# Rounds of the node stages of a graph network: seven strict turns, or neighbouring rounds in flight together

## The edit

Each round is cut into parts (`update`, `scale`, `finish` on VectorE; `deviation`, `normalise`, `take_tables`, `take_turned` on ScalarE; `turn_sums`, `turn_nodes`, `multiply` on TensorE), and each engine's program interleaves the parts of neighbouring rounds. `taken` is signalled as soon as VectorE has read the sums. The work buffers (`stats`, `mv`, `std`, `tab`, `tab_t`, `hT`, `b`) have two halves, used in turn, and the stores count on one semaphore for each half.

Some wide passes are replaced. In stage 1 the product with `dinv9` and the two additions of h's shares become seven narrow products and seven narrow multiply-adds, with the factor of each block as a scalar. In stage 4 the product with 1/degree and the share of `b_msg` become narrow ones in the same way, and `b_self` is added by a matmul with a row of ones. In stage 0 the product of h with `dinv` goes into the scale and bias of the activation. In stage 2 the copies out of PSUM go to ScalarE, three blocks at a time. In stage 3 the attention's denominators are made for 14 and then for the other 35 blocks at the start, instead of in each round. GpSimd zeroes `acc`, one round's columns at a time, once they have been turned.

The core of the diff; the loops that it replaces stand above, in the kernel before, and most removed lines are left out.

```diff
+        rounds = sh.node_rounds
+        width = 136 if layer == 2 else D
+        a = sb("a", [P, 2, NB, D])
+        stats = sb("stats", [P, 2, NB, 6])
+        mv = sb("mv", [P, 2, NB, 2])
+        std = sb("std", [P, 2, NB])
         kept = layer in (0, 3)
...
         to = sb("to", [P, NB, 4]) if layer == 2 else None
...
+        hT = sb("hT", [P, 2, NB, P]) if layer in (2, 4) else None
...
+        if layer == 0:
+            rs_h = sb("rs_h", [P, rounds * NB])
+            sf_h = sb("sf_h", [P, rounds * NB])
+        if layer == 1:
+            own = sb("own", [P, sh.blocks])
...
+            ends_turned = [sem(f"ends_turned{i}") for i in range(2)]
+            m_taken = sem("m_taken")
+            em_ready = sem("em_ready")
+            sc = sb("sc", [P, sh.blocks, 8])
+            em = sb("em", [P, sh.blocks, 4])
+            rest = sb("rest", [P, sh.blocks])
+            pd = [psum(f"pd{i}", [512]) for i in range(2)]
+            early = 2 * NB
+            halves = ((0, early), (early, sh.blocks))
...
+            b = sb("b", [P, 2, NB, D])
+            ones_row = sb("ones_row", [1, P])
...
+                def turn_sums(r):
+                    if r >= rounds:
+                        return
                     if r:
                         pe.wait_ge(taken, START + r)
...
+                    last.then_inc(turned, 1)
+                def turn_ends(i):
+                    at, end = halves[i]
+                    for n in range(at, end):
+                        last = nc.tensor.transpose(pd[i][:, (n - at) * 8:(n - at) * 8 + 8],
+                                                   att.both[:, n * P:(n + 1) * P], core.ident[0:2 * H, 0:2 * H])
+                    last.then_inc(ends_turned[i], 1)
+                def turn_nodes(r):
+                    if layer == 2:
+                        pe.wait_ge(h_ready, START + r + 1)
+                    else:
+                        pe.wait_ge(again_ready, START + r + 1)
+                    if r:
+                        pe.wait_ge(hT_ready, START + r)
+                    for b_ in range(NB):
+                        h_b = core.h[:, r * NB + b_, :] if layer == 2 else again[:, r % 2, b_, :]
+                        last = nc.tensor.transpose(ph[:, b_, :], h_b, core.ident[:, :])
+                    last.then_inc(h_turned, 1)
+                def multiply(r):
+                    pe.wait_ge(hT_ready, START + r + 1)
+                    if layer == 2:
+                        if r:
+                            pe.wait_ge(tab_taken, START + r)
                         for b_ in range(NB):
...
+                            last = nc.tensor.matmul(pw2[:, b_ // 3, (b_ % 3) * 136:(b_ % 3) * 136 + 136],
+                                                    hT[:, r % 2, b_, :], w.att[:, :], start=True, stop=True)
+                    else:
+                        if r:
+                            pe.wait_ge(taken, START + r)
+                        pe.wait_ge(consts_ready, START + 1)
                         for b_ in range(NB):
...
+                            nc.tensor.matmul(pw[:, b_, :], hT[:, r % 2, b_, :], w.self_[:, :], start=True, stop=False)
+                            last = nc.tensor.matmul(pw[:, b_, :], ones_row[:, :], w.rows[0:1, 0, :], start=False, stop=True)
+                    last.then_inc(product, 1)
+                if layer == 3:
+                    turn_ends(0)
+                    turn_sums(0)
+                    turn_ends(1)
+                    for r in range(1, rounds):
+                        turn_sums(r)
+                elif layer == 1:
+                    for r in range(rounds):
+                        turn_sums(r)
+                elif layer == 2:
+                    turn_sums(0)
+                    turn_sums(1)
+                    for r in range(rounds):
+                        turn_nodes(r)
+                        turn_sums(r + 2)
+                        multiply(r)
+                else:
+                    for r in range(rounds):
+                        turn_nodes(r)
+                        turn_sums(r)
+                        multiply(r)
+        if 0 < layer < 4:
+            @block.gpsimd
+            def _(pool):
+                for r in range(rounds):
+                    end = (r + 1) * NB * P if r < rounds - 1 else sh.cols
+                    pool.wait_ge(turned, START + r + 1)
+                    nc.gpsimd.memset(core.acc[:, r * NB * P:end], 0.0)
         @block.scalar
         def _(act):
             def h_again(r):
...
+                if x_from is None or r >= rounds:
                     return
                 act.wait_ge(x_loaded[r], loads_of(r) * DMA)
                 if r >= 2 and layer == 1:
@@ -1944,132 +2004,212 @@
                                                 scale=core.rstd[:, n:n + 1], bias=core.shift[:, n:n + 1])
                 last.then_inc(again_ready, 1)
...
+            def take_turned(r):
+                if r >= rounds or layer not in (2, 4):
+                    return
+                act.wait_ge(h_turned, START + r + 1)
+                if r >= 2:
+                    act.wait_ge(product, START + r - 1)
+                nc.scalar.copy(hT[:, r % 2, :, :], ph[:, 0:NB, :]).then_inc(hT_ready, 1)
+            def deviation(r):
+                if r >= rounds:
+                    return
                 act.wait_ge(var_ready, START + r + 1)
...
+                if r >= 2:
+                    act.wait_ge(scale_ready, START + r - 1)
+                nc.scalar.activation(std[:, r % 2, :], mv[:, r % 2, :, 1], ACT.Sqrt, bias=core.eps[:, :]).then_inc(std_ready, 1)
+            def take_tables(r):
+                if layer != 2 or r < 0:
+                    return
+                act.wait_ge(product, START + r + 1)
+                if r >= 2:
+                    act.wait_ge(stored[r % 2], START + (r // 2) * DMA)
+                    act.wait_ge(split_ready, START + r - 1)
+                for at in range(0, NB, 3):
+                    k = min(3, NB - at)
+                    last = nc.scalar.copy(tab[:, r % 2, at:at + k, :],
+                                          pw2[:, at // 3, 0:k * 136].rearrange("p (b c) -> p b c", c=136))
+                last.then_inc(tab_taken, 1)
+            def normalise(r):
                 act.wait_ge(scale_ready, START + r + 1)
...
+                if layer == 1 and r >= 2:
+                    act.wait_ge(stored[r % 2], START + (r // 2) * DMA)
+                if layer == 4 and r >= 2:
+                    act.wait_ge(done, START + r - 1)
                 for b_ in range(NB):
...
+                    n = r * NB + b_
+                    rs, sf = rstd[:, n:n + 1], shift[:, n:n + 1]
+                    xin = core.x[:, n, :]
                     if layer == 4:
...
+                        last = nc.scalar.activation(a[:, r % 2, b_, :], b[:, r % 2, b_, :], ACT.Identity, scale=rs, bias=sf)
+                    elif layer == 1:
+                        nc.scalar.activation(tab[:, r % 2, b_, 0:32], xin[:, 0:32], ACT.Relu, scale=rs, bias=sf)
+                        last = nc.scalar.activation(tab[:, r % 2, b_, 32:128].rearrange("p (i u) -> p u i", i=3),
                                                     xin[:, 32:128].rearrange("p (u i) -> p u i", i=3),
                                                     ACT.Relu, scale=rs, bias=sf)
+                    elif layer == 0:
+                        last = nc.scalar.activation(core.h[:, n, :], xin, ACT.Relu, scale=rs_h[:, n:n + 1], bias=sf_h[:, n:n + 1])
                     else:
...
+                        last = nc.scalar.activation(core.h[:, n, :], xin, ACT.Relu, scale=rs, bias=sf)
                 last.then_inc(h_ready, 1)
+            if layer == 3:
+                for i, (at, end) in enumerate(halves):
+                    act.wait_ge(m_taken, START + i + 1)
+                    nc.scalar.activation(em[:, at:end, :], sc[:, at:end, 4:8], ACT.Exp, scale=-1.0).then_inc(em_ready, 1)
+            h_again(0)
+            if layer == 4:
+                take_turned(0)
+            h_again(1)
+            deviation(0)
+            for r in range(rounds):
+                if layer == 4:
+                    take_turned(r + 1)
+                h_again(r + 2)
+                deviation(r + 1)
+                normalise(r)
+                take_tables(r - 1)
                 if layer == 2:
...
+                    take_turned(r)
+            take_tables(rounds - 1)
         @block.vector
         def _(dve):
...
+            link = Chain(dve, chain)
+            def row(i):
+                return w.rows[:, i:i + 1, :].broadcast_to([P, NB, D])
+            def col(t, r, b_):
+                return t[:, r * NB + b_:r * NB + b_ + 1]
+            def ends(i):
+                at, end = halves[i]
+                dve.wait_ge(ends_turned[i], START + 1)
+                nc.vector.tensor_copy(sc[:, at:end, :], pd[i][:, 0:(end - at) * 8].rearrange("p (n c) -> p n c", c=8)).then_inc(m_taken, 1)
```

(159 more changed lines are left out.)

142 lines of the change are left out of this document (4 added, 138 removed).

## The program it belongs to

```python
h = jnp.maximum(_layernorm(x, axis=-1), 0.0)
x = x + _L0_gnn_ref(h, edge_index)     # h + relu(0.9 * agg + 0.1 * h), agg: normalised sum over edges and self loops
h = jnp.maximum(_layernorm(x, axis=-1), 0.0)
x = x + _L1_gnn_ref(h, edge_index, edge_attr_9, w0, w1, w2, w3, w4)      # tensor products, summed
h = jnp.maximum(_layernorm(x, axis=-1), 0.0)
x = x + _L2_gnn_ref(h, edge_index, edge_attr_64, W_node, W_edge, a)      # attention with 4 heads
h = jnp.maximum(_layernorm(x, axis=-1), 0.0)
x = x + _L3_gnn_ref(h, edge_index, W_self, b_self, W_msg, b_msg, ln_gamma, ln_beta)
# _L3: combined = h @ W_self + b_self + (segment_sum(h[src]) @ W_msg + degree * b_msg) / max(degree, 1)
#      relu(layernorm(combined) * ln_gamma + ln_beta)
```

## Where the time went without the edit

| what | value |
|---|---|
| time, median of 3 | 6360.49 us (6359.95 to 6365.24) |
| the profiled execution | 6383.91 us, span 6382.1 us |
| instructions | 95,341 |
| TensorE busy in the span | 4234.5 us, 66% |
| VectorE busy in the span | 2645.2 us, 41% |
| ScalarE busy in the span | 2329.8 us, 37% |
| GpSimd busy in the span | 4149.6 us, 65% |

### Its profile

The page is one execution under the profiler, slowest core; times in us unless marked ns, Lnnn a source line. Parts: engine busy times, 40 slices in busy tenths (PEclk is TensorE's granted clock), DMA queues, the critical chain, the costliest instruction groups (busy, mean ns, idle before and its releaser), DMA issues. The chain is left out here.

```text
span 6382.1 us, 95341 instructions
## 1 busy us (share of the span) xinstructions
PE 4234.5 (66%) x26942; PEld 3602.4 (56%) x26942; DVE 2645.2 (41%) x8481; ACT 2329.8 (37%) x5406; POOL 4149.6 (65%) x4064
## 2 busy tenths in 40 slices
PE   3179995366666566666653777777776777459982
PEld 3147663365566555556653666666666666346662
DVE  4798664311211111111125555555555555442224
ACT  0135554211111111111113666666666666421002
POOL 0067773477777777777743777777777777257760
PEclk7579997677777777777765677677667767579996
DMA  3024443122222222222211333333333333145541
GB/s 58 26 92 157 160 160 102 48 53 53 53 53 53 53 52 53 53 52 53 53 38 46 76 77 80 81 80 81 81 81 74 79 81 80 43 163 177 177 134 32
DMA packets 363836, 510.13 MB, mean 80 GB/s; under 512 B 200192, under 2 KB 258774, under 8 KB 352657
## 3 DMA queue, kind: packets, MB, share of 16 engines
q0 software_dynamic: 129536, 268.78, 16.7%
q1 hardware_dynamic: 234137, 239.31, 12.1%
HBM read 416.50 MB, written 91.05 MB: 80 GB/s over the span
## 5 line engine op out<-in xcount | busy, mean ns | idle before, releaser
L2386 POOL DMA_INDIRECT rows_l<-table,idx_l x1568 | 1619.9, 1033 | 634.7 <-issue 477.4
L2744 POOL DMA_INDIRECT rows_l<-table,idx_l x1568 | 1560.9, 996 | 638.3 <-issue 476.4
L2522 PE MATMUL ps_l<-hoty_l,rows_l 128*128 128x144 f32 x3136 | 714.9, 411 | 783.2 <-issue 357.2
L1475 POOL DMA_INDIRECT rows_l<-table,row_idx x896 | 948.6, 1059 | 302.3 <-issue 271.7
L2522 PEld LDWEIGHTS ps_l<-hoty_l,rows_l 128*128 128x128 f32 x3136 | 658.5, 294 | 817.5 <-issue 620.0
L3030 PE MATMUL p_sum_l<-wrow_l,hot_l 128*128 128x136 f32 x3136 | 699.6, 393 | 241.1 <-ACT hot_l L3115 238.1
L3030 PEld LDWEIGHTS p_sum_l<-wrow_l,hot_l 128*128 128x128 f32 x3136 | 639.8, 292 | 307.9 <-issue 182.8
L2470 DVE TENSOR_TENSOR acc<-acc,pw_l 128x128 f32 x196 | 56.5, 289 | 1681.8 <-PE pw_l L2546 1675.5
L2408 ACT COPY agg_l<-ps_l 128x432 f32<-128x432 f32 (+1 forms) x588 | 280.6, 479 | 1270.3 <-PE ps_l L2522 1269.4
L2535 PE MATMUL pm_l<-w_mix,agg_l 128*128 128x128 f32 x3528 | 526.5, 314 | 0.0
L2535 PEld LDWEIGHTS pm_l<-w_mix,agg_l 128*128 128x128 f32 x3528 | 516.6, 232 | 2.6
(11 more groups left out here) (552 smaller groups left out, 6851.4 us busy)
## 6 DMA issues: line engine op xcount, KB each, us to landing
rows_l<-table,idx_l POOLq DMA_INDIRECT x3136
e_l<-in_edge_attr SPq DMA_DIRECT2D x196, 256.0 KB, 2.7
counts_table<-x_nodes SPq DMA_DIRECT2D x22, 1568.0 KB, 5.6
x_nodes<-counts_table SPq DMA_DIRECT2D x22, 1568.0 KB
counts_table<-h_nodes SPq DMA_DIRECT2D x21, 1568.0 KB
h_nodes<-counts_table SPq DMA_DIRECT2D x21, 1568.0 KB
rows_l<-table,row_idx POOLq DMA_INDIRECT x896
raw_l<-in_edge_attr SPq DMA_DIRECT2D x49, 144.0 KB
```

What stands on the lines that cost most here:

```text
L1475: pool.indirect_dma_start(out=rows[:, slot, j, :], out_offset=None, in_=table, in_offset=bass.IndirectOffsetOnAxis(ap=what[:, j:j + 1], ax ...
L2386: pool.indirect_dma_start(out=rows[:, u, j, :], out_offset=None, in_=table, in_offset=bass.IndirectOffsetOnAxis(ap=idx[:, u, j:j + 1], axi ...
L2522: last = nc.tensor.matmul(ps[n][:, at:at + Y * RANGE], rows[:, u, t, :], hoty[:, s, t, :, :].rearrange("p c d -> p (c d)"), start=True, st ...
L2744: pool.indirect_dma_start(out=rows[:, u, j, :], out_offset=None, in_=table, in_offset=bass.IndirectOffsetOnAxis(ap=idx[:, u, j:j + 1], axi ...
```

## Timing with the edit

The edit saved 3.0% of the run time.

The changed kernel takes 6171.82 us (median of 8; 6163.71 to 6187.62), against 6364.14 us for the kernel before in the same runs: a ratio of 0.9695 (95% interval 0.9681 to 0.9708), 192 us less. The forecast was 6118 us with 6085 to 6160: faster, as forecast, but 54 us short of it.

The account below looks back on a forecast made before the run. Bound: the serial round, no engine near full. Overlap was to cut the node stages from 593 to 341 us, saving 252, less 10 for lost overlap: 6360 - 242 = 6118 us, 8 times in 10 between 6085 and 6160.

Parts of the forecast that it names:

- the serial round: In the five node stages, 593 us together: rounds run one after another, no engine near full; the last stage repeats every 20.9 us.
- stage 4 at 11.5 us a round, 102 us in all: Last node stage: VectorE about 72 us, TensorE about 65, handing over to each other; 22 us for head and tail.
- The bias by a matmul with a row of ones: In stage 4: the bias products raise TensorE from 50 us busy to about 65.
- orders that make an engine wait for a later round: All node stages: fixed engine order loses some overlap; 10 us taken off together with GpSimd and VectorE writing memory together.
- Stage 2 at TensorE's 49 us, 68 in all: Third node stage: TensorE's 49 us rules, narrow copies go to ScalarE; 68 us with head and tail, from 138.
- Stages 0, 1 and 3: Node stages of 58, 132 and 97 us: overlapped rounds bring them to 36, 75 and 60 us.
- The heads and tails of 0 and 3: Stages 0 and 3: first load and first round, last round and last store, added to the busiest engine's time.
- 6.4 MB of stores in stage 3: Stage 3: these must leave during the stage, so 60 us although VectorE needs about 37.
- one wide pass fewer: Stage 1: VectorE saves one wide pass and the 5.39 us zeroing, coming to about ScalarE's 55 us; stage 75 us.
- The forecast's loss from GpSimd and VectorE writing memory together: Where both engines write memory together some overlap is lost; 10 us taken off jointly with waits from fixed engine order.

## Afterwards

### Why the prediction was wrong in size and right in direction

**The direction and the main cause.** The forecast said that no engine was near full in the node stages, and that the serial round was the bound. That was right, and is the main cause of the measured 192 us. With every new operation kept but the rounds put strictly one after another, the kernel took 6362.4 us, 0.9977 of the kernel before. The node stages then took 569.5 us, against 386.3 with the rounds overlapped and 584.0 before: 183 of the 198 us won there are overlap (measured on the new operations), 14.5 the net of the lighter passes, the moved copies, the zeroing on GpSimd and the dearer bias. VectorE's busy time in these stages fell only from 264.6 to 212.0 us.

**The step that failed: stage 4 at 11.5 us a round, 102 us in all.** It took 141.1 us, its round 17.6. The step took VectorE as the busiest engine, at 72 us, and added a little for handovers; VectorE's time was nearly right (73.7 us). Two parts of the step were wrong.

- The size of a term. The bias by a matmul with a row of ones was put at 15 us of TensorE for the stage, 0.15 us for each of its 98 instructions; those of W_self had taken 0.19 on average in the kernel before. TensorE rose from 50.3 to 96.6 us, by 46. A weight tile of 1 row between tiles of 128 rows makes both dear: 0.36 us for each instruction at that level, of the old kind as of the new. With full-height weights filled with 1/128 the same number of matmuls ran at 0.21 us, TensorE was busy 55.0 us and the kernel took 6140.8 us; with the 1-row product kept but nothing accumulated it stayed at 6175.8. In the set-up of the changed kernel, 1-row tiles one after another take 0.21 us too. So it is the alternation, and neither the accumulation, nor the count, nor the 1-row tile by itself. The Trainium skill, page "TensorE: Matmul & The Clock Gate", section "Step-by-step: what each phase is for", says of the weight load that "row count K doesn't matter here", and that a weight load is pulled ahead of running matmuls where the row groups don't conflict or the background buffer takes it. On the time of a load the trace agrees at both heights: two loads take 0.50 us in the alternating stream, whether of 1 row or of 128. On the pulling ahead it agrees for 128 rows throughout, where the loads follow one another without a pause; where the heights alternate, each new pair begins 0.22 us after the last load has ended, and there the measurement decides.
- The bound. I added a handover to the busiest engine's time. In truth the fixed order of ScalarE's program closed a chain over three engines: products 9.9 us, addition, mean and variance, root, normalising and copy 7.6 us, together the 17.5 us of a round, with VectorE idle for 6.34 us of it. It takes both parts to lose the 30 us: with the bias back on VectorE the stage took 107.7 us, and with only the copy of the turned h put ahead of the root it took 111.5, the 1-row products still there. Either repair leaves the stage 6 to 10 us above the 102; what holds that rest was not tested. The prediction named orders that make an engine wait for a later round as a risk and took 10 us off the saving for all stages, a round number without a sum behind it; this order alone, with the dear products in its chain, cost three times that.

**Stage 2 at TensorE's 49 us, 68 in all: the bound was wrong.** It took 83.2 us. TensorE was not the bound: it was busy for only 38.4, with a granted clock of 0.71 of full speed instead of 0.54. The timeline shows one round's closed chain: ScalarE normalises, TensorE turns these nodes and only then the sums of a later round, VectorE adds and takes the moments, ScalarE takes the root and normalises again.

```profile
3223.51 2.80 ACT L2057 ACTIVATE h_nodes<-x_nodes,shift_n,rstd_n 128x128 f32<-128x128 f32 x7
...
3226.36 1.75 PE L1938 MATMUL ph_n<-ident,h_nodes 128*128 128x128 f32 x7 [3.81 <-ACT h_nodes L2057]
...
3227.91 1.70 PE L1919 MATMUL pt_n<-ident,acc 128*128 128x128 f32 x7
...
3229.64 1.09 DVE L2127 TENSOR_TENSOR x_nodes<-x_nodes,pt_n 128x896 f32<-128x896 f32 x1 [1.53 <-PE pt_n L1919]
...
3230.99 1.45 DVE L1815 BATCH_NORM_STATS2 stats_n<-x_nodes 128x6 f32<-128x128 f32 x7 [0.26 <-DVE x_nodes L2127]
...
3233.20 0.30 ACT L2021 ACTIVATE std_n<-mv_n,eps 128x7 f32<-128x7 f32 x1 [4.15 <-DVE mv_n L1819]
...
3233.49 2.80 ACT L2057 ACTIVATE h_nodes<-x_nodes,shift_n,rstd_n 128x128 f32<-128x128 f32 x7
```

Turning the sums first cut the round from 9.98 to about 8.7 us and the stage by 6 us, to 77.2. The trace of that run shows a second closed chain behind the first:

```profile
3234.68 1.09 DVE L2129 TENSOR_TENSOR x_nodes<-x_nodes,pt_n 128x896 f32<-128x896 f32 x1
...
3238.52 2.80 ACT L2057 ACTIVATE h_nodes<-x_nodes,shift_n,rstd_n 128x128 f32<-128x128 f32 x7
...
3241.22 1.03 ACT L2032 COPY tab_n<-pw_n 128x408 f32<-128x408 f32 x3
...
3242.29 0.18 DVE L2183 CAST tab_t_n<-tab_n 128x28 bf16<-128x28 f32 x1 [3.81 <-ACT tab_n L2032]
...
3243.28 1.09 DVE L2129 TENSOR_TENSOR x_nodes<-x_nodes,pt_n 128x896 f32<-128x896 f32 x1
```

ScalarE's copy of the older round's tables stands behind the normalising in its program, VectorE waits 3.81 us for it, splits the terms, and only then adds the next sums, 8.60 us after the last addition. That is read from the trace; no run moved this copy.

**Stages 0, 1 and 3: near.** 29.0, 81.0 and 52.0 us against 36, 75 and 60. The heads and tails of 0 and 3 were put too long: their rounds of 2.88 and 4.87 us are ScalarE's 2.8 + 0.3 less a little, and VectorE's own work. The 6.4 MB of stores in stage 3 did not hold it, at 52.0 us. That these two stages came out 15 us under hid part of the error in the sum. In stage 1 the narrow passes were the small error: "one wide pass fewer" assumed that seven narrow passes cost about what a wide one does; they take 1.9 us against 1.09, so 14 of them (3.8 us) replaced four wide ones (4.5), and VectorE was busy 58.0 us. In stage 4 the same trade cost VectorE about half a microsecond a round.

**Writing together with GpSimd: no cost seen.** The forecast's loss from GpSimd and VectorE writing memory together did not show: seven operations for mean and variance take 1.45 us both before and after, those that ran beside GpSimd's zeroing 0.28 us each like the others, and GpSimd needs 0.84 us for a round's columns, off the path.

### What to carry to other kernels

Busy sums bound an overlapped loop only if no chain closes over the engines: write down, for each engine's fixed order, what one round's result must pass before the next round can start there, add up that loop, and put ahead of it whatever is ready earlier. Price a matmul trick by the stream that it is put into: a 1-row bias product between full tiles cost 0.36 us for each instruction around it at the 1.2 GHz level, against 0.21, while a full-height tile of 1/128, or one wide vector pass, did the same addition and took some 30 us less. Replacing a wide broadcast pass by seven narrow ones with a scalar pays only where it removes more than one wide pass.

### What the runs showed of the hardware that was not expected

- Alternating weight tiles of 128 rows and 1 row: 0.36 us an instruction at the 1.2 GHz level and 0.21 at 2.4 GHz, against 0.21 and 0.11 with all tiles of 128 rows (f32, 128 columns), and 0.21 at the 1.2 GHz level with all tiles of 1 row. The 0.36 us stay without accumulation.
- The same stage ran at different granted clocks: the mean over stage 4 was 0.58 of full speed in the changed kernel and 0.73 with full-height bias weights, although TensorE was busy for 96.6 us in the one and 55.0 in the other. What made the difference was not tested.
- One pass over 128 columns takes VectorE 0.27 us in a row of seven, where 896 columns in one pass take 1.09.
